# Attention: probabilities split in rows and turned by DMA transposes in place of TensorE transposes

**Trace summary.** The page is one execution under the profiler, slowest core; times in us unless marked ns, Lnnn a source line. Parts: engine busy times, 40 slices in busy tenths (PEclk is TensorE's granted clock), DMA queues, the critical chain, the costliest instruction groups (busy, mean ns, idle before and its releaser), DMA issues. The chain is left out here.

```text
span 3495.4 us, 46925 instructions
## 1 busy us (share of the span) xinstructions
PE 3275.8 (94%) x17548; PEld 1290.8 (37%) x17548; DVE 2116.9 (61%) x2659; ACT 1545.0 (44%) x1675; POOL 558.5 (16%) x694
## 2 busy tenths in 40 slices
PE   5887999999999999999978899999999999999998
PEld 2443545554545555555434222222222222222222
DVE  5884333333333333333245888888888888888887
ACT  2332111111111111111134777777777777777775
POOL 1220000000000000000043222222222222222222
PEclk8998999999999999999989999999999999999999
DMA  2222122222222222222021989999999999999997
GB/s 81 71 71 97 61 67 61 65 65 61 63 63 66 66 66 66 66 66 63 12 85 58 202 194 214 213 210 214 206 217 214 217 206 213 211 214 211 215 208 161
DMA packets 180808, 452.51 MB, mean 129 GB/s; under 512 B 17024, under 2 KB 17024, under 8 KB 180672
## 3 DMA queue, kind: packets, MB, share of 16 engines
q0 software_dynamic: 75856, 218.40, 31.2%
q1 hardware_dynamic: 104816, 232.29, 21.3%
HBM read 249.30 MB, written 25.17 MB: 79 GB/s over the span
## 5 line engine op out<-in xcount | busy, mean ns | idle before, releaser
L1099 ACT ACTIVATE w_w<-w_psD,neg_unit 128x1024 f32<-128x1024 f32 x1024 | 1084.4, 1110 | 418.7 <-PE w_psD L1204 341.0
L1125 DVE SCALAR_TENSOR_TENSOR w_w<-adj_tile,w_w 128x2048 f32<-128x2048 f32 x512 | 1159.4, 2286 | 84.6 <-ACT w_w L1099 83.5
L1218 PE MATMUL w_psO<-w_w,feats 128*64 128x512 f32 x4096 | 993.4, 606 | 0.0
L535 PE MATMUL a_psS<-hT_hi,a_gT 128*128 128x512 f16 x2048 | 653.0, 381 | 10.5 <-DMA a_gT<-g_dram 10.5
L569 ACT ACTIVATE a_pT_hi<-a_psT 128x512 f16<-128x512 f32 x256 | 152.7, 597 | 1038.6 <-PE a_psT L526 1038.6
L1070 POOL DMA_DIRECT2D w_partial<-w_w x416 | 356.5, 857 | 943.2 <-DMA w_partial<-w_w 733.5
L616 DVE SCALAR_TENSOR_TENSOR a_mean<-a_psU,a_recip,v_unit 128x512 f32<-128x512 f32 x32 | 24.0, 751 | 628.4 <-issue 608.8
L1218 PEld LDWEIGHTS w_psO<-w_w,feats 128*64 128x64 f32 x4096 | 248.8, 136 | 398.5 <-issue 384.6
L535 PE MATMUL a_psS<-hT_lo,a_gT 128*128 128x512 f16 x1024 | 390.0, 381 | 0.0
L546 PE MATMUL a_psU<-v_hi,a_pT_lo 128*128 128x512 f16 x1024 | 388.6, 379 | 0.0
L546 PE MATMUL a_psU<-v_lo,a_pT_hi 128*128 128x512 f16 x1024 | 388.4, 379 | 0.0
(11 more groups left out here) (176 smaller groups left out, 2180.8 us busy)
## 6 DMA issues: line engine op xcount, KB each, us to landing
adj_tile<-adjT SPq DMA_DIRECT2D x256, 512.0 KB, 5.1
w_partial<-w_w POOLq DMA_DIRECT2D x224, 512.0 KB, 5.6
a_adj<-adj SPq DMA_DIRECT2D x128, 512.0 KB, 3.7
w_partial<-w_w POOLq DMA_DIRECT2D x224, 256.0 KB, 5.8
q_xin<-x SPq DMA_DIRECT2D x32, 256.0 KB, 2.6
g_dram<-q_gT POOLq DMA_DIRECT2D x32, 256.0 KB, 2.3
a_gT<-g_dram SPq DMA_DIRECT2D x32, 256.0 KB, 3.8
a_x_in<-x POOLq DMA_DIRECT2D x32, 256.0 KB, 2.9
```

The costliest lines, as they stand in the source:

```text
L535: mm = pe.matmul(psS[c % 2][:, :], gT[:, b.parity, g, t * P:(t + 1) * P], res[hT][:, t, c * TPC:(c + 1) * TPC, :], start=(i == 0), stop=(i ...
L1099: act.activation(w[:, slot, 2 * i:2 * i + 2, :], psD[i][:, :].rearrange("p (a m) -> p a m", a=2), ACT.Exp, scale=res["neg_unit"][:, :]).th ...
L1125: dve.scalar_tensor_tensor(out=w[:, slot, :, :], in0=adj[:, pair % AS, g % 2, :].unsqueeze(1).broadcast_to([P, GH, MC]), scalar=0.0, in1=w ...
L1218: mm = pe.matmul(psO[pair][F * i:F * i + F, :], feats[:, k, F * head:F * head + F], w[:, slot, 2 * pair + i, :], start=(k == 0), stop=(k = ...
```

**Timings so far.**

| what | value |
|---|---|
| time, median of 3 runs | 3495.84 us (3495.17 to 3496.53) |
| the profiled execution: own time / span | 3496.91 us / 3495.4 us |
| TensorE matmul busy (PE), whole span | 3275.8 us (94%) |
| VectorE (DVE) / ScalarE (ACT) busy | 2116.9 us (61%) / 1545.0 us (44%) |
| L526, transposes of the probabilities, first and last start | 324.9 us and 1730.1 us |
| L569, copy of the high part from PSUM (128x512), mean of 256 | 597 ns |
| L592, low part from PSUM (128x512), mean of 256 | 691 ns |
| L602, score chunk taken from PSUM (128x512), mean of 256 | 749 ns |

**Reference program.**

```python
def attention(H, A, W_Q, W_K, W_V):               # H, x: 4096 x 512; A: 4096 x 4096
    scale = 1.0 / jnp.sqrt(H.shape[1])
    scores = jnp.einsum('nd,md->nm', H @ W_Q, H @ W_K)
    attn = jax.nn.softmax(scores * A * scale, axis=1)
    return attn @ (H @ W_V)

h = jnp.maximum(layernorm(x), 0.0)
x = x + attention(h, adj, W_Q, W_K, W_V)
h = jnp.maximum(layernorm(x), 0.0)
x = x + graph_layer(h, adj, kernels, attn_self, attn_neigh, biases)
```

**Change tried.** The probabilities are split into fp16 parts where they lie in rows, right after the exponential: ScalarE writes `p_hi` and VectorE `p_lo`, in four turns of 1024 columns. SP issues a DMA transpose of each (128x1024, 256 KB, SBUF to SBUF; eight for a block) into the buffers `pT_hi` and `pT_lo`, which keep their size and number. TensorE's transposes and their PSUM tiles are gone; its step is now all score chunks of block j, then the weighted mean of block j-1, which waits for the transposes of a turn and reports each turn used. SP's step issues the loads of block j and then the transposes of block j-1.

```diff
@@ -451,6 +451,8 @@
 def attend(nc, ident, res):
 
 
+    TURN = 1024
+    TURNS = N // TURN
     with ExitStack() as stack:
         sb, ps, sem = open_allocator(nc, stack, "a_")
         adj = sb("adj", [P, N])
@@ -467,7 +469,8 @@
         x_in = sb("x_in", [P, D])
         x1_out = sb("x1_out", [P, D])
         psS = [ps("psS0"), ps("psS1")]
-        psT = [ps("psT0"), ps("psT1")]
+        p_hi = sb("p_hi", [P, N], F16)
+        p_lo = sb("p_lo", [P, N], F16)
         psU = [ps("psU0"), ps("psU1")]
         stats = sb("stats", [P, 6])
         mv = sb("mv", [P, 2])
@@ -478,10 +481,11 @@
         scale_ready = sem("scale_ready")
         scores_ready, scores_taken = sem("scores_ready"), sem("scores_taken")
         neg_ready, exp_ready = sem("neg_ready"), sem("exp_ready")
-        pT_ready, pT_high, pT_low = sem("pT_ready"), sem("pT_high"), sem("pT_low")
-        u_ready, recip_ready, mean_ready = sem("u_ready"), sem("recip_ready"), sem("mean_ready")
+        p_high, p_low = sem("p_high"), sem("p_low")
+        pT_loaded, pT_used = [sem(f"pT_loaded{q}") for q in range(TURNS)], sem("pT_used")
+        recip_ready, mean_ready = sem("recip_ready"), sem("mean_ready")
         x1_ready = sem("x1_ready")
-        held, held_store = sem("held"), sem("held_store")
+        held, held_store, held_turn = sem("held"), sem("held_store"), sem("held_turn")
         block = stack.enter_context(nc.Block())
         adj_rows = res["adj"].rearrange("(b p) m -> b p m", p=P)
         x_rows = res["x"].rearrange("(b p) d -> b p d", p=P)
@@ -490,15 +494,26 @@
         @block.sync
         def _(sp):
             def step(at):
-                b = at(0)
-                ge(sp, scores_ready, CHUNKS * (b.number - 1))
-                sp.dma_start(gT[:, b.parity, :, :], res["g_dram"][b.number]).then_inc(g_loaded[b.parity], 16)
-                for q in range(CHUNKS // 2):
-                    ge(sp, scores_taken, CHUNKS * (b.number - 1) + 2 * q + 2)
-                    cols = slice(2 * q * CHUNK, (2 * q + 2) * CHUNK)
-                    sp.dma_start(adj[:, cols], adj_rows[b.number, :, cols]).then_inc(adj_loaded[q], 16)
-
-            pipeline(sp, step, 0)
+                b, a = at(0), at(1)
+                if b:
+                    ge(sp, scores_ready, CHUNKS * (b.number - 1))
+                    sp.dma_start(gT[:, b.parity, :, :], res["g_dram"][b.number]).then_inc(g_loaded[b.parity], 16)
+                    for q in range(CHUNKS // 2):
+                        ge(sp, scores_taken, CHUNKS * (b.number - 1) + 2 * q + 2)
+                        cols = slice(2 * q * CHUNK, (2 * q + 2) * CHUNK)
+                        sp.dma_start(adj[:, cols], adj_rows[b.number, :, cols]).then_inc(adj_loaded[q], 16)
+                if a:
+                    for q in range(TURNS):
+                        cols = slice(q * TURN, (q + 1) * TURN)
+                        ge(sp, pT_used, TURNS * (a.number - 1) + q + 1)
+                        hold(sp, held_turn)
+                        for kept, natural, ready in ((pT_hi, p_hi, p_high), (pT_lo, p_lo, p_low)):
+                            sp.wait_ge(ready, TURNS * a.number + q + 1)
+                            hold(sp, held_turn)
+                            sp.dma_start_transpose(kept[:, cols].rearrange("p (k n) -> p k n", n=P), natural[:, cols]
+                                                   ).then_inc(pT_loaded[q], 16)
+
+            pipeline(sp, step, 1)
 
         @block.gpsimd
         def _(pool):
@@ -517,15 +532,6 @@
 
         @block.tensor
         def _(pe):
-            def transpose_p(a, c):
-                if c == 0:
-                    pe.wait_ge(exp_ready, a.number + 1)
-                ge(pe, pT_low, CHUNKS * a.number + c - 1)
-                for t in range(TPC):
-                    col = c * CHUNK + t * P
-                    mm = pe.transpose(psT[c % 2][:, t * P:(t + 1) * P], scores[:, col:col + P], ident[:, :])
-                mm.then_inc(pT_ready, 1)
-
             def score(b, c):
                 if c == 0:
                     pe.wait_ge(g_loaded[b.parity], 16 * (b.pair + 1))
@@ -540,19 +546,18 @@
             def weighted_mean(a):
                 ge(pe, mean_ready, a.number - 1)
                 for k in range(BLOCKS):
-                    if k % TPC == 0:
-                        pe.wait_ge(pT_low, CHUNKS * a.number + k // TPC + 1)
+                    if k % (TURN // P) == 0:
+                        pe.wait_ge(pT_loaded[k // (TURN // P)], 32 * (a.number + 1))
                     for i, (pT, v) in enumerate(((pT_lo, "v_hi"), (pT_hi, "v_lo"), (pT_hi, "v_hi"))):
                         mm = pe.matmul(psU[a.parity][:, :], pT[:, k * P:(k + 1) * P], res[v][:, k, :],
                                        start=(k == 0 and i == 0), stop=(k == BLOCKS - 1 and i == 2))
-                mm.then_inc(u_ready, 1)
+                    if k % (TURN // P) == TURN // P - 1:
+                        mm.then_inc(pT_used, 1)
 
             def step(at):
                 b, a = at(0), at(1)
-                for c in range(CHUNKS):
-                    if a:
-                        transpose_p(a, c)
-                    if b:
+                if b:
+                    for c in range(CHUNKS):
                         score(b, c)
                 if a:
                     weighted_mean(a)
@@ -562,19 +567,19 @@
         @block.scalar
         def _(act):
             def step(at):
-                b, a = at(0), at(1)
-                for c in range(CHUNKS):
-                    if a:
-                        act.wait_ge(pT_ready, CHUNKS * a.number + c + 1)
-                        act.activation(pT_hi[:, c * CHUNK:(c + 1) * CHUNK], psT[c % 2][:, :], ACT.Copy,
-                                       scale=P_SCALE).then_inc(pT_high, 1)
+                b = at(0)
                 if b:
 
                     act.wait_ge(neg_ready, b.number + 1)
                     act.activation(scores[:, :], scores[:, :], ACT.Exp, bias=neg_max[:, b.parity:b.parity + 1],
                                    accum_out=sums[:, b.parity:b.parity + 1]).then_inc(exp_ready, 1)
-
-            pipeline(act, step, 1)
+                    act.wait_ge(exp_ready, b.number + 1)
+                    for q in range(TURNS):
+                        cols = slice(q * TURN, (q + 1) * TURN)
+                        ge(act, pT_loaded[q], 32 * b.number)
+                        act.activation(p_hi[:, cols], scores[:, cols], ACT.Copy, scale=P_SCALE).then_inc(p_high, 1)
+
+            pipeline(act, step, 0)
 
         @block.vector
         def _(dve):
@@ -587,16 +592,13 @@
                     dve.wait_ge(scale_ready, b.number + 1)
                 for c in range(CHUNKS):
                     cols = slice(c * CHUNK, (c + 1) * CHUNK)
-                    if a:
-                        dve.wait_ge(pT_high, CHUNKS * a.number + c + 1)
-                        dve.scalar_tensor_tensor(out=pT_lo[:, cols], in0=psT[c % 2][:, :], scalar=P_SCALE,
-                                                 in1=pT_hi[:, cols], op0=ALU.mult, op1=ALU.subtract
-                                                 ).then_inc(pT_low, 1)
                     if b:
 
                         dve.wait_ge(adj_loaded[c // 2], 16 * (b.number + 1))
                         if c == 0:
                             ge(dve, neg_ready, b.number)
+                            ge(dve, p_high, TURNS * b.number)
+                            ge(dve, p_low, TURNS * b.number)
                         dve.wait_ge(scores_ready, CHUNKS * b.number + c + 1)
                         hold(dve, held)
                         dve.tensor_tensor_reduce(out=scores[:, cols], in0=psS[c % 2][:, :], in1=adj[:, cols],
@@ -607,11 +609,17 @@
                     dve.wait_ge(scores_taken, CHUNKS * (b.number + 1))
                     dve.tensor_reduce(neg_max[:, b.parity:b.parity + 1], maxes[:, :], AX.X, ALU.max,
                                       negate=True).then_inc(neg_ready, 1)
+                    for q in range(TURNS):
+                        cols = slice(q * TURN, (q + 1) * TURN)
+                        dve.wait_ge(p_high, TURNS * b.number + q + 1)
+                        dve.scalar_tensor_tensor(out=p_lo[:, cols], in0=scores[:, cols], scalar=P_SCALE,
+                                                 in1=p_hi[:, cols], op0=ALU.mult, op1=ALU.subtract
+                                                 ).then_inc(p_low, 1)
                 if a:
                     dve.wait_ge(exp_ready, a.number + 1)
                     dve.reciprocal(recip[:, :], sums[:, a.parity:a.parity + 1]).then_inc(recip_ready, 1)
                     dve.wait_ge(recip_ready, a.number + 1)
-                    dve.wait_ge(u_ready, a.number + 1)
+                    dve.wait_ge(pT_used, TURNS * (a.number + 1))
                     ge(dve, x1_ready, a.number)
                     dve.scalar_tensor_tensor(out=mean[:, :], in0=psU[a.parity][:, :], scalar=recip[:, :],
```

**Forecast.** The prediction took TensorE to bound the attention stage: 3496 us, less 110 for its transposes in 32 blocks, plus 4 for the last block's DMA transposes, gives 3390 us, range 3375 to 3850.

**After the run.** The kernel now needs 3.5% less time.

| | before | after |
|---|---|---|
| time, median | 3496.19 us (4 runs) | 3374.89 us (4 runs, 3373.46 to 3378.08) |
| ratio to before | | 0.9654, 95% interval 0.9637 to 0.9671 |
| the profiled execution: own time / span | 3496.91 / 3495.4 us | 3378.08 / 3376.5 us |

A forecast was written before the change was run, and what follows sets the result against it.

The forecast's parts named there:

- TensorE bounds the stage, and the transposes are 0.43 us of every chunk.: Attention stage: TensorE is busy for all 200.00 us; four transposes ahead of a score chunk hold it 0.43 us.
- The gain is 32 blocks of 3.4 us, 110 us.: Attention blocks: taking TensorE's transposes off the path saves 3.4 us in each of 32, 110 us, leaving about 41.5 a block.
- The probabilities are split some 6 to 12 us after the scores, and the transposes then have about 30 us.: After a block's last score chunk: parts ready 6 to 12 us later, then about 30 us before the mean needs them.
- A DMA transpose of 256 KB costs about what a plain load does, 3.8 us; above about 5 us the gain is lost.: DMA transposes of a block: eight at 3.8 us in a row take 30 us and fit; above about 5 each, gain shrinks.
- The strongest case on the other side: DMA transposes: 8 us each, eight take 64 us and set the block; time 4104 us; chance of slower 0.36.
- The last block's transposes have no scores to hide behind, which costs 4 us.: End of the attention stage: the last block's DMA transposes stand uncovered by scores, adding 4 us.

**Why the time fell, and where the prediction missed.**

The main cause: TensorE sets the pace of the attention stage, and its own transposes of the probabilities, 3.47 us in each block of 44.93, were part of that pace. The change takes them away and puts DMA transposes in their place that TensorE never waits for. With TensorE's transposes alone put back, their results unread, no copies from PSUM, and the DMA transposes still there, the kernel took 3487.1 us, where it took 3374.9 without them and 3495.4 before the change: 112 of the 121 us. The rest, 8.3 us, is nearly all in the last block (7.7 us), where those transposes ran with no score matmuls between them and waited for VectorE to empty their PSUM tiles.

The prediction said 3390 us, with a range of 3375 to 3850. The measured 3374.89 lies 15 us under the first and 0.1 us under the low end of the second. Its steps:

- *TensorE bounds the stage, and the transposes are 0.43 us of every chunk.* Right. A block went from 44.93 to 41.46 us in the mean of 30, which is 3.47 us where the prediction had 3.4. TensorE was busy for 200.00 of 200.00 us before and after.
- *The gain is 32 blocks of 3.4 us, 110 us.* Right for all but the last: the 30 blocks after the first gave 104.2 us and the start of the stage 2.5. At the start the exponential and the split of the first block stand bare: TensorE waited 6.8 us for VectorE there, where it had waited 5.0 us for the exponential.
- *The probabilities are split some 6 to 12 us after the scores, and the transposes then have about 30 us.* Right. In the last block the parts were ready 6 to 11 us after the last score matmul. In a block in the middle of the stage the first turn landed some 31 us before the mean that reads it. With SP made to wait for each transpose to land, so that eight in a row filled 28 us of a block, the time was 3374.7 us: unchanged.
- *A DMA transpose of 256 KB costs about what a plain load does, 3.8 us; above about 5 us the gain is lost.* The size was right, 3.1 to 3.2 us from issue to landing, although no row of before showed it. That the danger was real was shown as well: with each transpose done twice, one at a time, SP's row of sixteen set the block at 61 us and the time at 3997 us. The strongest case on the other side (a transpose takes 8 us, so that a row of eight sets the block at 64 us and the time at 4104 us) had a mechanism that this kernel shows when the row is long enough, but the transposes were not that slow.
- *The last block's transposes have no scores to hide behind, which costs 4 us.* This step failed, in sign as well as size: the last block gained 11.2 us. Two things were overlooked. After the change three of the last block's four turns have the weighted mean of the block before to hide behind, and the fourth has most of the last mean itself, which follows without a gap (20.71 us, the pace of any mean). Before the change the last block's own transposes, with no score matmuls between them, waited 4.3 us for the copies out of two PSUM tiles, and from about 1725 to 1732 us of the trace TensorE ran at a granted clock of 0.50 (1.2 GHz). They took 10.4 us, where with the transposes put back but no copies they took 3.5 at full clock. With four PSUM tiles in the kernel before, that block shrank from 31.94 to 28.50 us and the time by 4.2 us.

For the last block the prediction's sum holds a gain of 3.4 us and this cost of 4, so 0.6 us lost where 11.2 us were gained. That is 11.8 of the 15 us between 3390 us and the result. Of the rest, 2.4 us are the difference between the two profiled executions (118.9 us) and the medians (121.3 us), and 1 us lies behind the attention stage.

In the Trainium skill, Advanced Engine Details and Errata (section X-Bar Transpose (TRN2)) says that transposing DMAs are as fast as regular ones. By landing time this case agrees, 3.2 us beside 3.8 for a plain load of the same 256 KB from HBM; by the time that they hold the DMA engines it does not: 185 to 197 GB/s at a full share, beside 310 for the plain transfers of this stage, which go to and from HBM (the last section works both out).

**What to carry to other kernels.**

Where one engine is busy for the whole of a stage, look for work on it that another unit can do within the stage's slack, and price the gain by what the bounding engine is rid of, not by the copies that go with it. Before trusting a replacement, count its whole row on its own issuer, one at a time (here 8 x 3.4 us against 41.5 us): that bound needs no luck with overlap. Add what the issuer queues ahead of the row: behind five loads a transpose took 8 to 9 us to land. Price the first and the last round of a pipeline by themselves, in the old kernel as well as in the new, since a hand-over that is hidden in the steady blocks stands bare there.

**What the runs showed of the hardware.**

- One DMA transpose of 128x1024 two-byte elements (256 KB, SBUF to SBUF) took as a rule 1.23 to 1.28 us to issue on SP (at most 1.87) and a median of 3.1 to 3.2 us from issue to landing (3.0 to 5.7). The packets under 512 B rose from 17024 to 287360 in the whole kernel, 1056 for each of the 256 transposes.
- It holds the DMA engines for longer than a plain load of its size. The queue's packets took 32.8% of 3376.5 us after and 21.3% of 3495.4 us before, 363 us more of all 16 engines, or 1.42 us a transpose: 185 GB/s. The same sum with the transposes one at a time (32.2% of 3372.8 us) gives 1.33 us, 197 GB/s. Both are estimates that put the whole rise down to the transposes. Before the change, plain transfers alone moved 62 GB/s at a share of 0.20, or 310 GB/s at a full share.
- With each transpose done twice, one at a time, the one issued right behind five loads on the same queue landed after some 8 to 9 us in place of 3.1. That the loads are the cause is not isolated.
- Raising the DMA share of the stage from 0.20 to 0.46, with SBUF as source and destination, cost TensorE nothing that can be seen: with its own transposes put back beside the DMA transposes, a block took 44.92 us at that share, where it had taken 44.93 without DMA transposes.
- In the kernel before, after a wait of 2.96 us and eight transposes, the granted clock of TensorE fell from 1.00 (2.4 GHz) to 0.50 (1.2 GHz), and eight transposes took 1.97 us in place of 1.04. With 32 transposes in a row and no waits it stayed at 1.00.
